# Constant matmuls into an unread bank, in TensorE's waits outside the cross attentions of a two-layer Perceiver kernel

## The chip, the cores and the metric

The kernel runs on one core of a Trainium2 chip. Its time is device microseconds of the whole program, the median of three executions. One of the executions was profiled; its trace gives the rows below. The five engines are TensorE (PE, and PEld for its weight loads), VectorE (DVE), ScalarE (ACT), GpSimd (POOL) and SyncE (SP, which only issues the DMAs). Each takes its instructions in order and waits on semaphores.

## The reference, cut to what matters

`x` is 8 sequences of 64 tokens of width 128 (512 tokens in all), `ctx_768` is 8 sequences of 1601 keys of width 96. Six blocks follow each other, each behind a layer norm, each added to `x`:

```
x = x + _L0_xattn_ref(_layernorm(x), ctx_768, ..., mask)   # cross attention, 16 heads of 64, 1601 keys
x = x + _L0_attn_ref(_layernorm(x), ...)                   # linear attention, 32 heads of 4, relu
x = x + _L0_ffn_ref(_layernorm(x), ...)                    # gated layer, quantized weights and activations
x = x + _L1_xattn_ref(_layernorm(x), ctx_768, ...)         # cross attention again, no mask
x = x + _L1_attn_ref(_layernorm(x), ...)                   # 64x64 attention with an erf in place of softmax
x = x + _L1_ffn_ref(_layernorm(x), ...)                    # 8 experts of 160 slots, and an overflow layer
```

The linear attention takes `vk = sum over tokens of v_pad k`, then `vk q / (sum k q + EPS)`. The quantized layer rounds its input, the two products, the gate after the sigmoid and the product of gate and up, each by a scale taken from the largest magnitude of the whole tensor:

```
def act_qdq(x):
    scale = jnp.maximum(jnp.max(jnp.abs(x)) / qmax, 1e-12)
    return jnp.clip(jnp.round(x / scale), -qmax - 1.0, qmax) * scale
```

So each rounding waits for a maximum over all tokens and columns.

## The kernel before, in words

Everything lives on one core, and each engine has one written-out stream of instructions (`block.tensor`, `block.vector` and so on); semaphores tie them together. No planner chooses an order: TensorE's is the order of the lines.

The two cross attentions (`pe_attention`, called with `att0` or `att0s` for layer 0 and with `att1` for layer 1) are the long stages. Keys are taken in 13 chunks of 128 for each of the 8 sequences, queries as 1024 rows (16 heads by 64). `pe_queries` (from L795 on) makes the queries of all heads by L806 and, between them, maxima of blocks of scores (L404), which VectorE reduces (L417). VectorE's `dve_round` turns the maxima into f16 (L539), TensorE transposes them (`pe_misc` with `("shift", 0, 0)`, L320), VectorE writes the shift into the query rows (L518), and then `pe_scores` (L336 to L338) makes the scores of the first two chunks. From there `pe_step` repeats: scores of the chunk after next, maxima of the next sequence, and the products with the values (L351 to L355), while ScalarE makes the exponentials and VectorE the low halves.

The stages between and behind them are short and hang on each other, with TensorE in only some of the links:

- `pe_rows_out` transposes the result of an attention back; VectorE adds it to `xs` (L708) and does the layer norm in `dve_ln` (L681 to L691), with one step on GpSimd (L697). TensorE then transposes the normed rows (`pe_rows_T`, L702).
- Linear attention: L1383 (queries), L1385 (keys and values), L1396 and L1400 (sums over tokens, of 64 partitions, and of one column), L1408 and L1412 (products with the queries). VectorE divides (L1142 to L1146), L1421 projects.
- Meanwhile weights are transposed: L742 for the next attention, L1431 for the quantized layer; `pe_absorb` (L758 and L761) multiplies them head by head.
- Quantized layer: L1441 and L1443 are the two products. `pe_scales` (L874, L876) passes a maximum through TensorE twice, with VectorE between, four times in all. VectorE and ScalarE do the rounding between; L1454 is the down product.
- After the second cross attention: L1465 puts a bias into bank 2, then layer norm `l4`, L1470 to L1475, L1481 (scores), the erf on VectorE, L1488, layer norm `l5`, L1493 and L1498 (router), and then the experts (`hidden`, L1511 to L1513, and `expert_out`, L1523 to L1525). In these stages GpSimd splits the experts' weights (L732).

PSUM has 8 banks of 512 f32 columns; `bank(k)` is bank k. `ch` is an SBUF tile of f16 constants and `ident16` its first 128 columns, the identity. `cf` holds the f32 constants. SyncE's DMA queue holds the loads of weights for later stages; the change touches none of them.

Of the kernel before, what the change touches and what calls it, by code (L numbers as in the profile page):

```python
# [35 lines left out]
HALF = 512  # L36
# [74 lines left out]
def chunk(c):  # L111

    return c * P, min(P, KEYS - c * P)
# [9 lines left out]
def perceiver(nc, a, out):  # L123
    ctx = ExitStack()
    with ctx:
# [5 lines left out]
        def sem(name):  # L131
            if name not in sems:
                sems[name] = ctx.enter_context(nc.semaphore(name))
            return sems[name]
# [36 lines left out]
        ch = sb("ch", [P, H_END], F16)  # L171
# [55 lines left out]
        def bank(k):  # L227
            return PS[:, k * HALF:(k + 1) * HALF]
# [7 lines left out]
        ident16 = ch[:, H_ID:H_ID + P]  # L236
# [182 lines left out]
        def pe_attention(pe, t):  # L419
            if t is att0:  # L420
                pe_absorb(pe, "w0", 1, (bank(2), bank(3)))
                pe.wait_ge(sem("abs"), 8)
                pe_heads(pe, t)
            pe_queries(pe, t)
            pe_misc(pe, t, ("shift", 0, 0))
            pe.wait_ge(sem("ql"), HEADS + (HEADS // 2 if t is att1 else 0))
            if t is att1:
                pe.wait_ge(sem("ql_act"), HEADS // 2)
            pe.wait_ge(*t.free(("shift", 0, 0)))
            for g in range(2):  # L430
                pe_scores(pe, t, g, 0)
                pe_scores(pe, t, g, 1).then_inc(t.sem("scores"), 1)
            if t is not att1:
                pe.wait_ge(sem("ctx_nl"), B)
            for g in range(B * t.n):
                pe_step(pe, t, g)
            ready = [slice(0, B - 2), slice(B - 2, B)]
            pe.wait_ge(*t.free(("rows", B - 2, 0)))
            pe.wait_ge(*t.free(("rows", B - 2, 1)))
            pe_heads_out(t, ready[0], range(HEADS))  # L440
            for half in range(2):
                pe_misc(pe, t, ("rows", B - 1, half))
            for half in range(2):
                pe.wait_ge(*t.free(("rows", B - 1, half)))
            pe_heads_out(t, ready[1], range(HEADS)).then_inc(sem("heads_p"), 1)
# [206 lines left out]
        att1 = Att("x1", list(range(NCH)), None)  # L652
# [20 lines left out]
        def nth(tag):  # L673

            return LNS.index(tag) + 1
# [23 lines left out]
        def pe_rows_T(pe, src, dst, done):  # L699

            for t in range(TILES):
                ins = nc.tensor.transpose(dst[:, t * P:(t + 1) * P], src[:, t, :], ident)  # L702
            ins.then_inc(done, 1)
# [29 lines left out]

        def layer(tag):
            return int(tag[1])

        def pe_weights_T(pe, tag, banks, first=0):

# [133 lines left out]
        def pe_scales(pe, n, count):  # L872
            pe.wait_ge(sem("g0"), count)
            nc.tensor.transpose(bank(7)[0:n, 0:P], gq[:, 0:n], ident).then_inc(sem("gT"), 1)  # L874
            pe.wait_ge(sem("g2"), count)
            nc.tensor.matmul(bank(7)[:, 256:256 + n], cf[0:n, C_ONE:C_ONE + P], gr[0:n, 1:1 + n],  # L876
                             start=True, stop=True).then_inc(sem("gB"), 1)
# [456 lines left out]
        def _(pe):  # L1334
# [5 lines left out]
            for b in range(B):  # L1340
# [3 lines left out]
                for c in range(TAILS):  # L1344
                    _, n = chunk(TAIL0 + c)
# [7 lines left out]
                             start=True, stop=True).then_inc(sem("gp_p"), 1)  # L1353
# [8 lines left out]
                             start=True, stop=True).then_inc(sem("differ"), 1)  # L1362
# [13 lines left out]
            pe.wait_ge(sem("mid"), 16 * 5)  # L1376
            pe_rows_T(pe, sraw, bank(2), sem("sT"))

            pe.wait_ge(sem("ln_rows"), nth("l1"))
            pe_rows_T(pe, yn, bank(0), sem("ln_T"))  # L1380
            pe.wait_ge(sem("yT1"), 1)
            pe.wait_ge(sem("sTs"), 2)
            nc.tensor.matmul(bank(1), qkvT[:, 0:D], yT[:, :], start=True, stop=True).then_inc(sem("lq"), 1)  # L1383
# [9 lines left out]
            for odd in range(2):  # L1393
                r = slice(S * odd, S * odd + S)
                for t in range(TILES):
                    ins = nc.tensor.matmul(bank(odd)[:, t * P:(t + 1) * P], kk[r, t, :], vv[r, t, :],  # L1396
                                           start=True, stop=True)
                ins.then_inc(sem("kv"), 1)
                for t in range(TILES):
                    ins = nc.tensor.matmul(bank(2 + odd)[:, t:t + 1], kk[r, t, :], cf[r, C_ONE:C_ONE + 1],  # L1400
                                           start=True, stop=True)
                ins.then_inc(sem("ks"), 1)
            pe.wait_ge(sem("kvm"), 2)
            for t in range(TILES):
                for odd in range(2):
# [3 lines left out]
                for odd in range(2):  # L1409
# [6 lines left out]
            pe_weights_T(pe, "w1", range(4))  # L1416
            nc.tensor.matmul(bank(6), ones1, rows1[:, 0:D].unsqueeze(1).to_broadcast([1, TILES, D]),
                             start=True, stop=True)
            pe.wait_ge(sem("rat"), 1)
            for t in range(TILES):  # L1420
                ins = nc.tensor.matmul(bank(6)[:, t * P:(t + 1) * P], tl[:, 512 + t * P:512 + (t + 1) * P], projT[:, :],  # L1421
# [13 lines left out]
            pe_rows_T(pe, yn, bank(6), sem("ln_T"))  # L1435
            pe.wait_ge(sem("fwTs"), 3)
            pe_scales(pe, 1, 1)
            pe.wait_ge(sem("fy"), 2)
            pe.wait_ge(sem("abs"), 8 + 4)
            for k in range(3):  # L1440
                nc.tensor.matmul(bank(k), ffT[:, k, :], yT[:, :], start=True, stop=True).then_inc(sem("fg"), 1)  # L1441
            for k in range(3):
                nc.tensor.matmul(bank(3 + k), ffT[:, 3 + k, :], yT[:, :], start=True, stop=True).then_inc(sem("fu"), 1)  # L1443
            pe_scales(pe, 2, 2)
            pe.wait_ge(sem("g_step"), 6)
            pe_absorb(pe, "w1", 1, MISC)
            pe.wait_ge(sem("abs"), 8 + 8)
            pe_scales(pe, 1, 3)
            pe_scales(pe, 1, 4)
            pe.wait_ge(sem("fo"), 1)  # L1450
            gs = tl[:, 1536:3072]
            for t in range(TILES):
                for k in range(FC):
# [2 lines left out]
            ins.then_inc(sem("y"), 1)  # L1456

            pe.wait_ge(sem("abs"), 8 * 1 + 8)
            pe.wait_ge(sem("ln_rows"), nth("l3"))
            pe_rows_T(pe, yn, bank(6), sem("ln_T"))  # L1460
            pe.wait_ge(sem("yT3"), 1)
# [2 lines left out]

            nc.tensor.matmul(bank(2), ones1, rows1[:, D:2 * D].unsqueeze(1).to_broadcast([1, TILES, D]),  # L1465
                             start=True, stop=True)
            pe.wait_ge(sem("ln_rows"), nth("l4"))
            pe_rows_T(pe, yn, bank(0), sem("ln_T"))
            pe.wait_ge(sem("hank"), 16)
# [4 lines left out]
            for t in range(TILES):  # L1474
                ins = nc.tensor.matmul(bank(2)[:, t * P:(t + 1) * P], yT[:, t * P:(t + 1) * P], wqk1[:, 1, :],  # L1475
                                       start=False, stop=True, skip_group_check=True)
            ins.then_inc(sem("sv"), 1)
            pe.wait_ge(sem("sqks"), 1)
            for t in range(TILES):
                c = slice(t * P, (t + 1) * P)  # L1480
                ins = nc.tensor.matmul(bank(3)[:, c], tq[:, 1536 + t * P:1536 + (t + 1) * P],  # L1481
                                       tq[:, 1024 + t * P:1024 + (t + 1) * P], start=True, stop=True)
            ins.then_inc(sem("sim"), 1)
            pe.wait_ge(sem("attn"), 1)
            pe.wait_ge(sem("fills"), 7)
            pe.wait_ge(sem("svr"), 1)
# [4 lines left out]

            o = bank(1)[:, 0:TILES * EXPERTS]
            nc.tensor.matmul(o, ones1, rows1[:, 2 * D:2 * D + EXPERTS].unsqueeze(1).to_broadcast([1, TILES, EXPERTS]), start=True, stop=True)  # L1493
            pe.wait_ge(sem("ln_rows"), nth("l5"))
            pe_rows_T(pe, yn, bank(0), sem("ln_T"))
            pe.wait_ge(sem("yT5"), 1)
            for t in range(TILES):
                ins = nc.tensor.matmul(o[:, t * EXPERTS:(t + 1) * EXPERTS], yT[:, t * P:(t + 1) * P], rw[:, :],  # L1498
# [113 lines left out]
```

## Time and profile before

| | us |
|---|---|
| median of 3 executions | 741.88 |
| lowest and highest | 740.83, 743.02 |
| the profiled execution | 740.95 |
| its span, first to last instruction | 739.1 |
| TensorE busy in the span | 617.7 (84%) |
| VectorE busy | 535.8 (72%) |
| ScalarE busy | 410.7 (56%) |
| GpSimd busy | 78.7 (11%) |
| mean granted TensorE clock | 0.916 of 2.4 GHz |

The span is cut into 40 slices of 18.5 us for the page's rows of digits. The granted clock has two levels in this trace: 1.00 is 2.4 GHz and 0.50 is 1.2 GHz. A stretch's clock is the mean over it. Busy time counts the instruction, not what it waits for; TensorE's matmuls overlap, so the sum of their durations is more than the time they take in a row, and start-to-start distances are read from the chain of waits. "idle before <-releaser" is the wait ahead of a group and what ended it.

### The profile page before, as it was taken

The page shows a single profiled execution, that of the slowest core. Times are in us where ns is not written, and L with a number is a line of the kernel's source. Part 1 is how long each engine was busy: PE and PEld are TensorE (multiplying, and loading weights), DVE is VectorE, ACT ScalarE, POOL GpSimd, SP SyncE. Part 2 cuts the span into 40 slices and gives each one's busy share as a digit, 9 for nine tenths or more (in the row PEclk, how much of TensorE's full clock was granted, in tenths as well). Part 3 has the DMA queues.
Part 4 walks back from the last instruction along what each step waited for, and adds up shares of the span by engine and source line. Part 5 has one row for each costly group of instructions (what it writes and reads, how often), then busy time and mean ns, then how long its engine had stood idle before and what let it go on. Part 6 is the DMA issues. An engine that isn't in the chain of part 4 may idle for free.

```text
span 739.1 us, 13450 instructions
## 1 busy us (share of the span) xinstructions
PE 617.7 (84%) x5565; PEld 392.2 (53%) x5565; DVE 535.8 (72%) x817; ACT 410.7 (56%) x503; POOL 78.7 (11%) x84
## 2 busy tenths in 40 slices
PE   3596899899697638798999999999999999346997
PEld 3242566576475433265666666665656676223332
DVE  4566978873435756689898888989898752465997
ACT  1353788786102404465767777676767882512553
POOL 2706700000000000000000000000000000820121
PEclk9798999999868658899999999999999999755999
DMA  9304200001400000000000000000000004400000
GB/s 230 49 1 120 73 1 3 1 2 35 110 3 0 1 0 0 0 2 2 1 2 1 2 2 1 2 2 1 2 1 2 2 2 126 131 1 0 2 0 15
DMA packets 25686, 17.21 MB, mean 23 GB/s; under 512 B 14084, under 2 KB 23556, under 8 KB 25604
## 3 DMA queue, kind: packets, MB, share of 16 engines
q1 hardware_dynamic: 25621, 16.30, 8.6%
q8 instruction: 46, 0.75, 0.4%
q14 instruction: 19, 0.16, 0.1%
HBM read 16.02 MB, written 0.26 MB: 22 GB/s over the span
## 4 chain that ended last, share of the span: by engine, by line
PE 59%; DVE 27%; issue 5%; ACT 4%; POOL 2%; DMA 1%; SPq 0%; DVEq 0%; ACTq 0%
DVE Pl L505 6%; PE PS L336 6%; PE PS L337 6%; PE PS L338 6%; PE PS L312 6%; PE PS L351 5%; PE PS L355 4%; PE PS L353 4%; PE PS L806 4%; PE PS L390 3%; DVE mx L513 3%; DVE Qh L518 2%; PE PS L326 2%; DVE rows L691 2%; DVE Ql L1293 1%
## 5 line engine op out<-in xcount | busy, mean ns | idle before, releaser
L505 DVE TENSOR_TENSOR Pl<-pool,Ph 128x1024 f16<-128x1024 f32 (+1 forms) x136 | 167.5, 1232 | 33.8 <-ACT Ph L463 33.1
L513 DVE TENSOR_REDUCE mx<-PS 128x1 f32<-128x401 f32 (+1 forms) x272 | 152.8, 580 | 39.4 <-PE PS L312 36.2
L454 ACT ACTIVATE pool<-PS 128x1024 f32<-128x1024 f32 (+1 forms) x136 | 139.0, 1022 | 65.6 <-PE PS L338 63.7
L463 ACT ACTIVATE Ph<-pool 128x1024 f16<-128x1024 f32 (+1 forms) x136 | 143.7, 1056 | 44.0 <-PE PS L355 42.9
L351 PE MATMUL PS<-ctxNh,Ph 128*128 128x97 f16 (+1 forms) x1088 | 157.1, 206 | 8.4 <-DVE pool L549 5.9
L355 PE MATMUL PS<-ctxNh,Pl 128*128 128x97 f16 (+1 forms) x1088 | 156.8, 207 | 0.0
L353 PE MATMUL PS<-ctxNl,Ph 128*128 128x96 f16 (+1 forms) x1088 | 156.4, 205 | 0.0
L351 PEld LDWEIGHTS PS<-ctxNh,Ph 128*128 128x128 f16 (+1 forms) x1088 | 105.8, 97 | 28.5 <-ACT Ph L463 10.5
L353 PEld LDWEIGHTS PS<-ctxNl,Ph 128*128 128x128 f16 (+1 forms) x1088 | 105.6, 97 | 12.9
L336 PE MATMUL PS<-Qh,ctxTh 104*128 104x512 f16 (+3 forms) x272 | 105.7, 389 | 2.8 <-DVE Qh L518 2.8
L355 PEld LDWEIGHTS PS<-ctxNh,Pl 128*128 128x128 f16 (+1 forms) x1088 | 105.6, 97 | 0.0
L337 PE MATMUL PS<-Ql,ctxTh 96*128 96x512 f16 (+1 forms) x272 | 105.4, 388 | 0.0
L338 PE MATMUL PS<-Qh,ctxTl 96*128 96x512 f16 (+1 forms) x272 | 104.6, 385 | 0.0
L312 PE MATMUL PS<-ctxTh,Qh 96*128 96x401 f16 (+1 forms) x272 | 92.0, 338 | 10.7 <-DVE mx L513 5.9
L312 PEld LDWEIGHTS PS<-ctxTh,Qh 96*128 96x128 f16 (+1 forms) x272 | 26.2, 96 | 46.0 <-DVE mx L513 17.3
L338 PEld LDWEIGHTS PS<-Qh,ctxTl 96*128 96x128 f16 (+1 forms) x272 | 27.6, 101 | 33.7 <-issue 2.5
L806 PE MATMUL PS<-rows,pool 128*96 128x512 f32 x64 | 36.3, 671 | 6.2 <-issue 5.5
L969 POOL MEMSET Ql<- 128x512 f32 x1 | 0.5, 524 | 353.6 <-ACT ctxNh L726 353.6
L1061 ACT ACTIVATE Ql<-PS,vcol 128x512 f32<-128x512 f32 x36 | 24.7, 687 | 23.5 <-PE PS L1513 17.9
L336 PEld LDWEIGHTS PS<-Qh,ctxTh 104*128 104x128 f16 (+3 forms) x272 | 27.4, 101 | 17.8 <-issue 5.6
L475 ACT ACTIVATE pool<-PS 96x512 f32<-96x512 f32 x32 | 18.7, 591 | 32.2 <-PE PS L326 31.6
L337 PEld LDWEIGHTS PS<-Ql,ctxTh 96*128 96x128 f16 (+1 forms) x272 | 27.6, 101 | 11.9 <-issue 1.9
(247 smaller groups left out, 821.7 us busy)
## 6 DMA issues: line engine op xcount, KB each, us to landing
pool<-in_ctx_dram SPq DMA_DIRECT2D x8, 432.0 KB, 3.7
ctxTh<-in_L_ffn_w_dram SPq DMA_DIRECT2D x12, 256.0 KB, 5.4
pool<-in_ctx_dram SPq DMA_DIRECT2D x8, 144.0 KB
pool<-in_L_xattn_Wq_dram SPq DMA_DIRECT2D x2, 512.0 KB, 4.5
pool<-in_L_xattn_Wo_dram SPq DMA_DIRECT2D x2, 512.0 KB, 9.3
ctxTl<-in_L_ffn_w_dram SPq DMA_DIRECT2D x4, 256.0 KB, 6.0
pool<-in_L_xattn_Wkv_dram SPq DMA_DIRECT2D x2, 384.0 KB, 8.7
ch<-in_ch_dram SPq DMA_DIRECT2D x1, 552.0 KB, 7.8
```

Of the source, the lines that this page charges most:

```text
L312: ins = nc.tensor.matmul(o[:, 0:n], Qh[0:t.mrows, b * ROWS + j * P:b * ROWS + (j + 1) * P], ctxTh[0:t.mrows, b * KPAD + k0:b * KPAD + k0 + n],
L336: nc.tensor.matmul(o, ctxTh[0:t.krows, at], Qh[0:t.krows, q], start=True, stop=False)
L337: nc.tensor.matmul(o, ctxTh[0:CD, at], Ql[0:CD, q], start=False, stop=False)
L338: ins = nc.tensor.matmul(o, ctxTl[0:CD, at], Qh[0:CD, q], start=False, stop=t.mask != "full")
L351: nc.tensor.matmul(o, Ph[0:n, q], ctxNh[0:n, at:at + CD + 1], start=(i == 0 and j % 4 == 0), stop=False, skip_group_check=True)
L353: nc.tensor.matmul(o[:, 0:CD], Ph[0:n, q], ctxNl[0:n, at:at + CD], start=False, stop=False, skip_group_check=True)
L355: ins = nc.tensor.matmul(o, Pl[0:n, q], ctxNh[0:n, at:at + CD + 1], start=False, stop=(i == t.n - 1), skip_group_check=True)
L454: nc.scalar.activation(P32[0:n, at], PS[0:n, at], ACT.Exp).then_inc(t.sem("exp"), 1)
L463: nc.scalar.activation(Ph[0:n, at], P32[0:n, at], ACT.Copy).then_inc(t.sem("p_high"), 1)
L505: nc.vector.tensor_tensor(Pl[0:n, at], P32[0:n, at], Ph[0:n, at], ALU.subtract).then_inc(t.sem("p_low"), 1)
L513: nc.vector.tensor_reduce(mx[:, b % 2, k:k + 1], o[:, 0:t.slices[k % t.ns][1]], X, ALU.max)\
L806: nc.tensor.matmul(bank(h % 4)[0:CD, :], Ah[:, h, :], yT[:, :], start=True, stop=True)\
```

## The change: what it does

A helper `pe_busy(o, n)` issues n matmuls with the identity as stationary operand and 512 columns of `ch` as moving operand, into the given bank. Nothing reads what they write, and each real matmul that uses the bank later starts its own accumulation (`start=True`) or its bank isn't used again before that. No semaphore is involved. Calls of it are put ahead of waits of TensorE: 15 and 2 around layer norm `l1`, 3 and 9 in the linear attention, 6, 7, 12, 22 and 9 in the quantized layer, 17 before `l3`, 6 and 5 before the first scores of the second cross attention, 50 before `l4`, 6 and 32 in the erf attention, 16 and 3 around `l5`; 220 in all. In `pe_attention` the transpose `("shift", 0, 0)` moves behind the wait on `ql`, and for `att1` behind the one on `ql_act` too. The stages ahead of the first cross attention, and the attentions' own loops, aren't touched.

```
--- before.py
+++ after.py
@@ -422,10 +422,13 @@
                 pe.wait_ge(sem("abs"), 8)
                 pe_heads(pe, t)
             pe_queries(pe, t)
-            pe_misc(pe, t, ("shift", 0, 0))
             pe.wait_ge(sem("ql"), HEADS + (HEADS // 2 if t is att1 else 0))
             if t is att1:
                 pe.wait_ge(sem("ql_act"), HEADS // 2)
+                pe_busy(bank(0), 6)
+            pe_misc(pe, t, ("shift", 0, 0))
+            if t is att1:
+                pe_busy(bank(0), 5)
             pe.wait_ge(*t.free(("shift", 0, 0)))
             for g in range(2):
                 pe_scores(pe, t, g, 0)
@@ -733,6 +736,11 @@
 
         def layer(tag):
             return int(tag[1])
+
+        def pe_busy(o, n):
+
+            for _ in range(n):
+                nc.tensor.matmul(o, ident16, ch[:, 0:HALF], start=True, stop=True)
 
         def pe_weights_T(pe, tag, banks, first=0):
 
@@ -1376,8 +1384,10 @@
             pe.wait_ge(sem("mid"), 16 * 5)
             pe_rows_T(pe, sraw, bank(2), sem("sT"))
 
+            pe_busy(bank(7), 15)
             pe.wait_ge(sem("ln_rows"), nth("l1"))
             pe_rows_T(pe, yn, bank(0), sem("ln_T"))
+            pe_busy(bank(7), 2)
             pe.wait_ge(sem("yT1"), 1)
             pe.wait_ge(sem("sTs"), 2)
             nc.tensor.matmul(bank(1), qkvT[:, 0:D], yT[:, :], start=True, stop=True).then_inc(sem("lq"), 1)
@@ -1400,6 +1410,7 @@
                     ins = nc.tensor.matmul(bank(2 + odd)[:, t:t + 1], kk[r, t, :], cf[r, C_ONE:C_ONE + 1],
                                            start=True, stop=True)
                 ins.then_inc(sem("ks"), 1)
+            pe_busy(bank(7), 3)
             pe.wait_ge(sem("kvm"), 2)
             for t in range(TILES):
                 for odd in range(2):
@@ -1416,6 +1427,7 @@
             pe_weights_T(pe, "w1", range(4))
             nc.tensor.matmul(bank(6), ones1, rows1[:, 0:D].unsqueeze(1).to_broadcast([1, TILES, D]),
                              start=True, stop=True)
+            pe_busy(bank(7), 9)
             pe.wait_ge(sem("rat"), 1)
             for t in range(TILES):
                 ins = nc.tensor.matmul(bank(6)[:, t * P:(t + 1) * P], tl[:, 512 + t * P:512 + (t + 1) * P], projT[:, :],
@@ -1435,18 +1447,23 @@
             pe_rows_T(pe, yn, bank(6), sem("ln_T"))
             pe.wait_ge(sem("fwTs"), 3)
             pe_scales(pe, 1, 1)
+            pe_busy(bank(3), 6)
             pe.wait_ge(sem("fy"), 2)
             pe.wait_ge(sem("abs"), 8 + 4)
             for k in range(3):
                 nc.tensor.matmul(bank(k), ffT[:, k, :], yT[:, :], start=True, stop=True).then_inc(sem("fg"), 1)
             for k in range(3):
                 nc.tensor.matmul(bank(3 + k), ffT[:, 3 + k, :], yT[:, :], start=True, stop=True).then_inc(sem("fu"), 1)
+            pe_busy(bank(6), 7)
             pe_scales(pe, 2, 2)
             pe.wait_ge(sem("g_step"), 6)
             pe_absorb(pe, "w1", 1, MISC)
             pe.wait_ge(sem("abs"), 8 + 8)
+            pe_busy(bank(6), 12)
             pe_scales(pe, 1, 3)
+            pe_busy(bank(6), 22)
             pe_scales(pe, 1, 4)
+            pe_busy(bank(6), 9)
             pe.wait_ge(sem("fo"), 1)
             gs = tl[:, 1536:3072]
             for t in range(TILES):
@@ -1456,6 +1473,7 @@
             ins.then_inc(sem("y"), 1)
 
             pe.wait_ge(sem("abs"), 8 * 1 + 8)
+            pe_busy(bank(7), 17)
             pe.wait_ge(sem("ln_rows"), nth("l3"))
             pe_rows_T(pe, yn, bank(6), sem("ln_T"))
             pe.wait_ge(sem("yT3"), 1)
@@ -1464,6 +1482,7 @@
 
             nc.tensor.matmul(bank(2), ones1, rows1[:, D:2 * D].unsqueeze(1).to_broadcast([1, TILES, D]),
                              start=True, stop=True)
+            pe_busy(bank(5), 50)
             pe.wait_ge(sem("ln_rows"), nth("l4"))
             pe_rows_T(pe, yn, bank(0), sem("ln_T"))
             pe.wait_ge(sem("hank"), 16)
@@ -1475,12 +1494,14 @@
                 ins = nc.tensor.matmul(bank(2)[:, t * P:(t + 1) * P], yT[:, t * P:(t + 1) * P], wqk1[:, 1, :],
                                        start=False, stop=True, skip_group_check=True)
             ins.then_inc(sem("sv"), 1)
+            pe_busy(bank(5), 6)
             pe.wait_ge(sem("sqks"), 1)
             for t in range(TILES):
                 c = slice(t * P, (t + 1) * P)
                 ins = nc.tensor.matmul(bank(3)[:, c], tq[:, 1536 + t * P:1536 + (t + 1) * P],
                                        tq[:, 1024 + t * P:1024 + (t + 1) * P], start=True, stop=True)
             ins.then_inc(sem("sim"), 1)
+            pe_busy(bank(5), 32)
             pe.wait_ge(sem("attn"), 1)
             pe.wait_ge(sem("fills"), 7)
             pe.wait_ge(sem("svr"), 1)
@@ -1491,8 +1512,10 @@
 
             o = bank(1)[:, 0:TILES * EXPERTS]
             nc.tensor.matmul(o, ones1, rows1[:, 2 * D:2 * D + EXPERTS].unsqueeze(1).to_broadcast([1, TILES, EXPERTS]), start=True, stop=True)
+            pe_busy(bank(5), 16)
             pe.wait_ge(sem("ln_rows"), nth("l5"))
             pe_rows_T(pe, yn, bank(0), sem("ln_T"))
+            pe_busy(bank(5), 3)
             pe.wait_ge(sem("yT5"), 1)
             for t in range(TILES):
                 ins = nc.tensor.matmul(o[:, t * EXPERTS:(t + 1) * EXPERTS], yT[:, t * P:(t + 1) * P], rw[:, :],
```

## Rows read from the trace of the kernel before

**Rows 1.** The page: granted clock in 40 slices, and the chain's shares.

```profile
PEclk9798999999868658899999999999999999755999
...
PE 59%; DVE 27%; issue 5%; ACT 4%; POOL 2%; DMA 1%; SPq 0%; DVEq 0%; ACTq 0%
```

**Rows 2.** Busy time by stretches: stretch, length, five engines, PEclk, DMA share, GB/s.

```profile
198.80:208.90 10.10, 6.50 (x14) 3.91 (x14) 3.13 (x15) 1.25 (x3) 1.01 (x1) 0.50 0.49 113
209.00:212.30 3.30, 2.72 (x28) 2.72 (x29) 1.92 (x5) 0.00 (x0) 0.00 (x0) 1.00 0.00 0
212.40:219.20 6.80, 6.01 (x29) 5.93 (x29) 1.14 (x2) 0.00 (x0) 0.00 (x0) 0.50 0.01 2
...
226.10:229.40 3.30, 3.30 (x20) 3.26 (x18) 2.11 (x10) 1.71 (x4) 0.51 (x1) 0.50 0.00 0
...
246.60:273.80 27.20, 13.37 (x60) 11.86 (x61) 17.86 (x23) 8.30 (x8) 0.00 (x0) 0.50 0.00 1
...
308.00:314.70 6.70, 6.48 (x16) 2.39 (x17) 1.30 (x2) 3.21 (x4) 0.00 (x0) 0.50 0.00 0
315.00:610.00 295.00, 284.66 (x3286) 188.48 (x3284) 253.33 (x359) 214.63 (x215) 0.00 (x0) 1.00 0.01 2
639.10:680.00 40.90, 15.77 (x58) 11.22 (x59) 24.81 (x50) 5.21 (x9) 13.34 (x8) 0.50 0.00 0
```

**Rows 3.** Chain of waits, linear attention: start, us, piece.

```profile
205.58 3.43 PE PS L1385 x8
...
210.73 0.45 PE PS L1400 x5
...
212.10 1.15 PE PS L1400 x8
...
214.02 1.22 PE PS L1408 x4
...
219.42 0.45 PE PS L1408 x4
```

**Rows 4.** Timeline from 200 to 285 us: start, us, group, wait ahead.

```profile
201.71 1.11 PE L702 MATMUL PS<-cf,rows 128*128 128x128 f32 x4 [4.11 <-DVE rows L691]
...
229.94 1.11 DVE L691 TENSOR_SCALAR rows<-xs,mv,rstd 128x128 f32<-128x128 f32 x4 [1.13 <-POOL rstd L697]
...
232.90 0.67 PE L702 MATMUL PS<-cf,rows 128*128 128x128 f32 x4
...
236.42 4.45 PE L1441 MATMUL PS<-rows,pool 128*128 128x512 f32 x6 [1.76 <-DVE rows L1158]
...
240.71 2.74 PE L1443 MATMUL PS<-rows,pool 128*128 128x512 f32 x6
...
269.07 5.20 PE L1454 MATMUL PS<-pool,Ql 128*128 128x128 f32 x24 [2.56 <-DVE Ql L1193]
...
280.67 4.48 PE L806 MATMUL PS<-rows,pool 128*96 128x512 f32 x6 [0.69 <-ACT rows L1037]
```

**Rows 5.** Chain of waits, first scores of the second cross attention.

```profile
310.09 0.43 PE PS L337
...
315.23 0.22 PE PS L337
```

**Rows 6.** Chain of waits after the second cross attention.

```profile
651.29 2.09 PE PS L1473 x2
...
656.58 2.09 PE PS L1481 x8
...
675.57 1.87 PE PS L1498 x8
677.44 0.44 PE PS L1511
```

**Rows 7.** TensorE's waits from 618 to 685 us: total, times, longest.

```profile
PE PS L702 <- DVE rows L691: 16.8, 2, 12.9
PE PS L1488 <- DVE Ql L1252: 8.5, 1, 8.5
```

More of the change, by code:

```diff
@@ L424, in pe_attention @@
             pe_queries(pe, t)
-            pe_misc(pe, t, ("shift", 0, 0))
             pe.wait_ge(sem("ql"), HEADS + (HEADS // 2 if t is att1 else 0))
@@ L428, in pe_attention @@
                 pe.wait_ge(sem("ql_act"), HEADS // 2)
+                pe_busy(bank(0), 6)
+            pe_misc(pe, t, ("shift", 0, 0))
+            if t is att1:
+                pe_busy(bank(0), 5)
             pe.wait_ge(*t.free(("shift", 0, 0)))
@@ L735, in layer, with pe_busy @@
             return int(tag[1])
+        def pe_busy(o, n):
+            for _ in range(n):
+                nc.tensor.matmul(o, ident16, ch[:, 0:HALF], start=True, stop=True)
         def pe_weights_T(pe, tag, banks, first=0):
@@ L1377, in _ @@
             pe_rows_T(pe, sraw, bank(2), sem("sT"))
+            pe_busy(bank(7), 15)
             pe.wait_ge(sem("ln_rows"), nth("l1"))
             pe_rows_T(pe, yn, bank(0), sem("ln_T"))
+            pe_busy(bank(7), 2)
             pe.wait_ge(sem("yT1"), 1)
@@ L1402, in _ @@
                 ins.then_inc(sem("ks"), 1)
+            pe_busy(bank(7), 3)
             pe.wait_ge(sem("kvm"), 2)
@@ L1418, in _ @@
                              start=True, stop=True)
+            pe_busy(bank(7), 9)
             pe.wait_ge(sem("rat"), 1)
@@ L1437, in _ @@
             pe_scales(pe, 1, 1)
+            pe_busy(bank(3), 6)
             pe.wait_ge(sem("fy"), 2)
@@ L1443, in _ @@
                 nc.tensor.matmul(bank(3 + k), ffT[:, 3 + k, :], yT[:, :], start=True, stop=True).then_inc(sem("fu"), 1)
+            pe_busy(bank(6), 7)
             pe_scales(pe, 2, 2)
@@ L1447, in _ @@
             pe.wait_ge(sem("abs"), 8 + 8)
+            pe_busy(bank(6), 12)
             pe_scales(pe, 1, 3)
+            pe_busy(bank(6), 22)
             pe_scales(pe, 1, 4)
+            pe_busy(bank(6), 9)
             pe.wait_ge(sem("fo"), 1)
@@ L1458, in _ @@
             pe.wait_ge(sem("abs"), 8 * 1 + 8)
+            pe_busy(bank(7), 17)
             pe.wait_ge(sem("ln_rows"), nth("l3"))
@@ L1466, in _ @@
                              start=True, stop=True)
+            pe_busy(bank(5), 50)
             pe.wait_ge(sem("ln_rows"), nth("l4"))
@@ L1477, in _ @@
             ins.then_inc(sem("sv"), 1)
+            pe_busy(bank(5), 6)
             pe.wait_ge(sem("sqks"), 1)
@@ L1483, in _ @@
             ins.then_inc(sem("sim"), 1)
+            pe_busy(bank(5), 32)
             pe.wait_ge(sem("attn"), 1)
@@ L1493, in _ @@
             nc.tensor.matmul(o, ones1, rows1[:, 2 * D:2 * D + EXPERTS].unsqueeze(1).to_broadcast([1, TILES, EXPERTS]), start=True, stop=True)
+            pe_busy(bank(5), 16)
             pe.wait_ge(sem("ln_rows"), nth("l5"))
             pe_rows_T(pe, yn, bank(0), sem("ln_T"))
+            pe_busy(bank(5), 3)
             pe.wait_ge(sem("yT5"), 1)
```

## The prediction

> **What bounds the kernel now.** I read the page first. Its clock row says that TensorE ran at its upper level nearly everywhere and at less in slices 2, 4, 11 to 17 and 35 to 37; its chain of waits says that TensorE holds 59% of what sets the end and VectorE 27% [rows 1]. Then the busy time by stretches, cut where the granted clock steps: 0.50 is 1.2 GHz, 1.00 is 2.4 GHz [rows 2]. The reader should see three things there. The 295 us of the second cross attention run at 1.00 throughout. The stages between and after the attentions fall to 0.50 for long: 10.1, 6.8, 3.3, 27.2, 6.7 and 40.9 us are shown (two more, 236.3 to 239.6 and 277.3 to 284.0, look alike), some 105 us in all. And inside these stretches TensorE is busy for only part: 13.4 of 27.2 us, 15.8 of 40.9 us. The rest is VectorE, ScalarE or GpSimd time that TensorE waits for, and its clock can't change that. So the change can win only the half of TensorE's time that lies on the chain in low-clock stretches. Last I read the chain and TensorE's timeline in those stretches for that time [rows 3 to 6], and the waits, for the room that the constants have [rows 4, 7].
>
> **What the change adds.** 220 matmuls of 128x128 by 512 columns in f16, with no semaphore and a destination nobody reads. The nearest row is L337, 512 columns of f16 over 96 partitions: 0.22 us from start to start at the upper level and 0.43 us at the lower [rows 5]. So 220 x 0.22 = 48 us of TensorE time in waits, if the clock is up. Every group stands ahead of a wait, so it costs nothing while it is shorter than that wait. At 0.22 us: 15 take 3.3 of a 4.1 us wait before L702, 3 take 0.66 of the 0.77 us between L1400's end at 213.25 and L1408 at 214.02, 6 take 1.3 of 1.76 us before L1441, 9 take 2.0 of 2.56 us before L1454, 50 take 11.0 of 12.9 us, 32 take 7.0 of 8.5 us [rows 3, 4, 7]. All fit, with 0.1 to 1.9 us to spare. At 0.43 us none does: 6.45 in 4.1, 1.3 in 0.77, 2.6 in 1.76, 3.9 in 2.56, 21.5 in 12.9, 13.8 in 8.5. These six groups, 115 of the 220, would run over by 2.35 + 0.5 + 0.8 + 1.3 + 8.6 + 5.3 = 18.9 us. The cover is thus the clock itself: if that is gone, an overrun delays the next real matmul.
>
> **What it moves.** In the last attention the transpose of the maxima (L320) now stands behind the waits on `ql` and `ql_act` and six constants. Its own wait is for a rounding that VectorE does after all its `ql` work in program order, and the last `ql_act` is long done by then. I cost it at nothing; the upper end is one constant at 0.22 us, the lower end 0. No DMA and no other engine's order changes.
>
> **What the clock gives back**, term by term, each as the row at 0.50 less the same shape at 1.00.
> - Linear attention, entry. L702's four transposes took 1.11 us and take 0.67 at the upper level: 0.44 [rows 4]. L1383 is two matmuls of the shape of L1441, six of which took 4.45 us mostly low, against 2.74 for L1443's six: per matmul 0.86 to 0.43, so 0.85 for two. L1385's eight took 3.43 us on the chain [rows 3]; halved 1.7. VectorE copies each pair in step behind it, which could keep some: 1.4 to 1.7. Sum 3.0.
> - L1400: eight in 1.15 us against five in 0.45: 8 x 0.09 = 0.72, so 0.4 [rows 3].
> - L1408 and L1412: 32 matmuls from 214.02 to 220.33 = 6.3 us; at the upper level four take 0.45, so 3.6 + 0.2. Gain 2.5 [rows 3].
> - Weight transposes and the head products, 226.1 to 229.4: 3.3 us of busy TensorE at the low level, half is 1.65 [rows 2]. What is late next is the layer norm's rows, ready at 231.05 (L691 starts 229.94 and takes 1.11), against the transposes that use them at 232.90 [rows 4]. So at most 1.85 is free there and 1.65 fits; ScalarE copies between the products, so the other end is 0.8. I take 1.5.
> - L1441: 4.45 - 2.6 = 1.85 [rows 4].
> - L1454: 24 in 5.20 us; at 0.45 per four 2.7: 2.5 [rows 3, 4].
> - Layer norm before the attention (L702 again) 0.44; L806's first six, 4.48 us against 2.6: 1.9 [rows 4].
> - First scores: 6.5 us of busy time low in 308.0 to 314.7 [rows 2], 15 matmuls of 0.43 that would be 0.22 [rows 5]: at most 3.1. ScalarE's exponentials start when half are done and then hold the pace, so at least the first six count, 1.3. I take 2.0.
> - Late stages: two layer norms 0.88; L1473, 2.09 for two against 1.04: 1.0; L1481 and L1488, 2.09 each for eight against 1.05: 2.0; L1498 and the first experts' L1511 to L1513, 1.87 + 6 x 0.43 = 4.4 us low [rows 6], of which half would be 2.2, but VectorE's routing steps come between, so 1.3. Sum 5.2.
>
> Together 3.0 + 0.4 + 2.5 + 1.5 + 1.85 + 2.5 + 2.35 + 2.0 + 5.2 = 21.3 us. The small matmuls of the quantization's scales are left out; they add a few tenths.
>
> **What has to come off.** This is the gain if the clock never falls. I don't expect that. Between 209.0 and 212.3 TensorE is busy for 2.72 of 3.30 us, the clock is 1.00, and it falls all the same at 212.4 [rows 2]: L1396 uses 64 partitions and L1400 writes one column, so a busy engine was not enough. The change puts only 3 constants there, behind that work. If the clock falls, L1408's 2.5 are lost and the three constants run over by 0.5: 3.0 off. And the gaps between the scale steps of the quantized layer are only partly filled; 27.2 us low in the trace of before [rows 2]. I allow one fall there, ahead of the 9 constants: 1.3 of overrun and, say, a fifth of L1454's term, 1.8 in all, which lies between nothing and 1.3 + 2.5. 21.3 - 3.0 - 1.8 = 16.5 us.
>
> The profiled execution took 740.95 us with a span of 739.1; the median of the three timed is 741.88, a spread of 2.2 us. 740.95 - 16.5 = 724.4; against the median it would be 725.4. I predict 724.5 us.
>
> A rule that speaks against one term: the Trainium skill, "TensorE: Matmul & The Clock Gate", Part 4 on the PE-mode transpose, says that transposes don't count for the clock gate in the way matmuls do. By it the clock could not rise over a run of transposes, and the fourth term would fall away: 726.0 instead of 724.5. The trace has the case: from 226.1 to 229.4 TensorE was busy without a gap, mostly with transposes of weights, and the clock stepped from 0.50 to 1.00 at its end. So this trace doesn't agree, and the term stays.
>
> **Rivals.**
> - *All of it.* The clock stays up in every filled stretch: 740.95 - 21.3 = 719.7. For it: each group fits its wait at the upper level. Against it: the fall at 212.4 with a busy engine. 0.18.
> - *Half of it.* The parts of a wait left bare (1.9 us before the late L702, 1.5 before L1488, the gaps around the scales) are enough for a fall in half of the stretches, and the constants lift the clock only near their end: half of 21.3 is 10.6, less some 2 us of overruns: 732. For it: before the change even a wait of 1.76 us (before L1441) came with a fall. Against it: what the stretches before had in those waits was nothing at all. 0.20.
 Price: 18.9 us for the six groups, and the other 105 in proportion 17.3: 36 us, so 777; with the clock up for a part of each, about 750. It decides as soon as more than about half of the constants run low, since then the overruns exceed what the rest gives back. Against it: the identity is also the operand of the transposes at 226.1 to 229.4, and the clock rose over them. 0.07.
> - *Nothing.* The TensorE time in these stretches is paid for, and VectorE's chain takes its place at once: 741. Against it: in the chain the low-clock matmuls stand themselves, back to back with short VectorE pieces [rows 3, 6]. 0.05.
> - The forecast, 721 to 728: 0.50.
>
> What a measurement of this kernel can tell from no change is about 0.3%, 2.2 us. Faster 0.50 + 0.18 + 0.20 = 0.88, same 0.05, slower 0.07. The range: 718 holds the first rival with its unknowns, 733 holds the second; outside lie the slow side's 0.07, the 0.05 of nothing and a few hundredths below.
>
> **What would show it.** Clock 1.00 over 198.8 to 208.9 and over the stage that was 639.1 to 680.0; L1385's eight in 1.7 us; L1454's 24 in 2.7; L1473's two near 1.05; the 50 constants ending about 1.9 us before L702. A low stretch should remain over L1408. The low stretches before the first attention, which the change doesn't touch, should stay. I am wrong if constants show 0.43 us spacing over whole groups, if the wait on VectorE before L702 or L1488 is gone, or if the clock is up and the stages still take as long, because a VectorE or ScalarE wait grew by what TensorE lost.

## The result and the profile after

| us | before | changed |
|---|---|---|
| median | 742.45 | 723.78 |
| lowest and highest | 740.83, 743.46 | 722.19, 726.27 |
| profiled execution, its span | 740.95, 739.1 | 722.19, 720.4 |
| mean granted clock | 0.916 | 0.981 |
| TensorE busy | 617.7 | 646.4 |

The ratio is 0.975, with a 95% interval of 0.9726 to 0.9774, over four executions each. I had predicted 724.5 us (718 to 733). TensorE is busier by 29 us and the kernel is 18.7 us shorter. A fourth execution, of 743.46 us, moved the median of the kernel before from 741.88 to 742.45. The changed kernel's profiled execution is the shortest of the four and the one with the highest mean clock; the other three have 0.973 to 0.976.

The first view is the page of the changed kernel, the rows that answer to [rows 1], and the group of the constants from its costliest groups. `pe_busy` is L743 there; lines behind it have moved down (L702 is now L705, L806 is L814, L1454 is L1471).

```profile
PEclk9898999999999799999999999999999999999999
...
PE 59%; DVE 27%; issue 5%; ACT 5%; POOL 2%; DMA 1%; SPq 0%; DVEq 0%; ACTq 0%
...
L743 PE MATMUL PS<-ch 128*128 128x512 f16 x220 | 53.2, 395 | 0.7 <-ACT Bh L796 0.7
```

In the clock row, the dips in slices 11 to 17 and 35 to 37 are gone but for the one in slice 14. The next view is the busy time by stretches, cut where the clock steps in the changed kernel (columns as in [rows 2]):

```profile
198.80:208.90 10.10, 8.40 (x51) 5.54 (x50) 4.58 (x20) 1.25 (x3) 1.01 (x1) 1.00 0.48 115
209.00:214.40 5.40, 5.37 (x46) 4.74 (x45) 1.47 (x3) 0.00 (x0) 0.00 (x0) 1.00 0.00 0
239.10:249.20 10.10, 8.25 (x29) 5.05 (x28) 7.08 (x6) 7.19 (x8) 0.00 (x0) 0.50 0.00 0
249.30:259.40 10.10, 7.60 (x36) 3.42 (x35) 7.51 (x13) 0.92 (x1) 0.00 (x0) 1.00 0.00 0
259.60:262.90 3.30, 3.30 (x12) 2.19 (x11) 1.48 (x2) 0.00 (x0) 0.00 (x0) 0.50 0.02 5
263.00:600.00 337.00, 323.09 (x3471) 206.55 (x3471) 281.12 (x403) 235.39 (x246) 1.01 (x1) 1.00 0.01 1
621.00:664.00 43.00, 36.71 (x187) 18.33 (x187) 29.55 (x67) 11.12 (x17) 17.64 (x10) 1.00 0.03 8
```

Behind the first attention 13.4 us remain at 0.50, both stretches in the quantized layer; [rows 2] had some 105. The last stages, 40.9 us low before, are at 1.00 throughout. What that does to single groups stands in TensorE's timeline of the changed kernel, in the order of [rows 4]:

```profile
201.74 0.66 PE L705 MATMUL PS<-cf,rows 128*128 128x128 f32 x4 [0.87 <-DVE rows L694]
...
225.37 0.66 PE L705 MATMUL PS<-cf,rows 128*128 128x128 f32 x4
...
228.87 2.84 PE L1454 MATMUL PS<-rows,pool 128*128 128x512 f32 x6 [0.36 <-DVE rows L1166]
...
245.54 4.58 PE L743 MATMUL PS<-ch 128*128 128x512 f16 x12 [0.68 <-ACT Bh L796]
249.96 0.27 PE L882 MATMUL PS<-cf,gq 128*1 128x128 f32 x1
...
261.45 3.54 PE L1471 MATMUL PS<-pool,Ql 128*128 128x128 f32 x24
264.83 3.83 PE L743 MATMUL PS<-ch 128*128 128x512 f16 x17
...
270.88 2.81 PE L814 MATMUL PS<-rows,pool 128*96 128x512 f32 x6 [0.69 <-ACT rows L1045]
...
295.12 0.22 PE L320 MATMUL PS<-ch,m 128*8 128x128 f16 x1 [0.41 <-DVE m L542]
...
622.73 10.96 PE L743 MATMUL PS<-ch 128*128 128x512 f16 x50
635.68 0.66 PE L705 MATMUL PS<-cf,rows 128*128 128x128 f32 x4 [1.99 <-DVE rows L694]
...
651.01 1.16 PE L1509 MATMUL PS<-Ql 128*128 128x128 f32 x8 [1.59 <-DVE Ql L1260]
```

Three things are to be read here. Where the wait note stands behind a real matmul that follows constants ("0.87 <-DVE rows L694"), the constants ended inside the wait and cost nothing: the 50 left 1.99 us bare, and the 32 ahead of L1509 left 1.59. Where it is missing, as at L882 at 249.96, they ran over or ended just as the wait did. And the first product of the quantized layer (L1454 here, L1441 before) took 2.84 us for its six matmuls against 4.45. The overrun at L882 is seen from VectorE's side of the same trace:

```profile
246.19 1.75 DVE L1188 TENSOR_REDUCE gq<-Ql 128x1 f32<-128x1536 f32 x1
...
250.27 0.28 DVE L869 TENSOR_REDUCE gr<-PS 1x1 f32<-1x128 f32 x1 [2.33 <-PE PS L882]
```

The maximum was there at 247.94, and VectorE waited 2.33 us for L882, which on the scale ahead of this one took 0.36: 2.0 us lost.

### The profile page after: what moved, and what is told of

Read it like the earlier page. It is cut to its first block, busy times and chain, and to the rows that moved or that the text cites. A ratio compares the mean times of both kernels' runs of the same rounds, so it can differ in the third digit from the quotient of the medians.

```text
span 720.4 us, 13888 instructions
## 1 busy us (share of the span) xinstructions
PE 646.4 (90%) x5785; PEld 400.7 (56%) x5785; DVE 534.5 (74%) x817; ACT 409.7 (57%) x503; POOL 78.4 (11%) x84
## 4 chain that ended last, share of the span: by engine, by line
PE 59%; DVE 27%; issue 5%; ACT 5%; POOL 2%; DMA 1%; SPq 0%; DVEq 0%; ACTq 0%
DVE Pl L508 7%; PE PS L336 6%; PE PS L337 6%; PE PS L338 6%; PE PS L312 6%; PE PS L351 5%; PE PS L355 5%; PE PS L353 4%; PE PS L814 4%; DVE mx L516 3%; PE PS L390 3%; DVE Qh L521 2%; PE PS L326 2%; DVE rows L694 2%; DVE Ql L1301 2%
## 5 line engine op out<-in xcount | busy, mean ns | idle before, releaser
L743 PE MATMUL PS<-ch 128*128 128x512 f16 x220 | 53.2, 395 | 0.7 <-ACT Bh L796 0.7
L814 PE MATMUL PS<-rows,pool 128*96 128x512 f32 x64 | 33.5, 625 | 6.1 <-issue 5.4
L478 ACT ACTIVATE pool<-PS 96x512 f32<-96x512 f32 x32 | 18.7, 591 | 32.2 <-PE PS L326 31.6
L743 PEld LDWEIGHTS PS<-ch 128*128 128x128 f16 x220 | 21.4, 101 | 27.3 <-issue 5.3
```

Of the source, the lines that this page charges most:

```text
L743: nc.tensor.matmul(o, ident16, ch[:, 0:HALF], start=True, stop=True)
```

## Where the 18.7 us come from

Starts of the same TensorE groups in the two traces, and the time from one to the next:

| from, to (lines of before) | before | changed | saved |
|---|---|---|---|
| L702 at `l1` to L702 at `l2` | 201.71 to 232.90 = 31.19 | 201.74 to 225.37 = 23.63 | 7.56 |
| to the end of L1454 | 274.27: 41.37 | 264.99: 39.62 | 1.75 |
| to L806 | 280.67: 6.40 | 270.88: 5.89 | 0.51 |
| to L320 | 306.59: 25.92 | 295.12: 24.24 | 1.68 |
| to the heads' product L390 | 618.26: 311.67 | 604.42: 309.30 | 2.37 |
| to the end of the span | 739.1: 120.8 | 720.4: 116.0 | 4.9 |

The end of L1454 is the start of its group plus its time (269.07 + 5.20; in the changed kernel, where it is L1471, 261.45 + 3.54). The start of L390's 32 is read from the chain of waits in both kernels.

## The experiments

Each ran beside the kernel before on the same chip. Times are medians, ratios to the kernel before with their 95% interval.

**No constants, only the moved transpose.** The edit takes every `pe_busy(...)` call out and leaves `pe_misc(pe, t, ("shift", 0, 0))` behind the waits.

> All 220 constant matmuls are taken out; only the move of the transpose of the maxima behind the waits on ql stays. Theory (all of the gain is the clock): the time of before, 742.4 us, within 0.3%, clock 0.916. Rival (the moved transpose gives or costs something by itself): 740 or 745, with L320 later or earlier than in the kernel before against the rounding on VectorE (L539).

741.57 us against 742.33, ratio 0.9995 (0.997 to 1.002), clock 0.918. The interval holds 1, so the move is worth nothing that can be measured, as I had costed it; the gain is the constants'.

**Only the late constants.** One line stands for the twelve that are taken out.

```
-            pe_busy(bank(7), 15)        # and 2, 3, 9, 6, 7, 12, 22, 9, 17, and the 6 and 5 of att1
```

> Only the 107 constants after the second cross attention (50, 6, 32, 16, 3) stay; the 113 before it are out. Theory (each stage gives back its own low-clock time): of the 18.7 us that the two profiled spans differ by, 4.9 lie behind the second attention (from the head products on), so 742.4 - 4.9 = 737.5 us, clock near 0.94. Rival (the stages share the gain, since the clock carried into the attention helps it over its whole length): more than 2 us off that.

738.58 us, ratio 0.9945 (0.9914 to 0.9976): 3.8 us less than before, 1.1 us short of 737.5. Its profile has a fall of 3.4 us at 668.0, late in its last stages, and from L390 (619.84) to the end of its span (736.6) it takes 116.8 us where the changed kernel took 116.0. The fall lies over the 16 constants behind L1496, and from L1496 to the late L702 it takes 6.58 us where the changed kernel takes 5.71: these 0.9 us are most of what is missing. So the last stages pay for themselves. From L320 to L390 it takes 311.5 us, as the kernel before (311.67), so nothing here points to a gain that the stages share.

**Constants on one partition.**

```
-                nc.tensor.matmul(o, ident16, ch[:, 0:HALF], start=True, stop=True)
+                nc.tensor.matmul(o, ident16[0:1, :], ch[0:1, 0:HALF], start=True, stop=True)
```

> The 220 constants use one partition of both operands instead of 128; their columns and their order are the same. The question is what makes the clock fall over L1396 and L1400 in the kernel before, where TensorE was busy. If the number of partitions at work counts, the constants no longer hold the clock: it falls in the waits as before, the constants run at 0.43 us and overrun, 15 before L702 by 2.3 us, 50 by 8.6, 32 by 5.3, and the time is above 750 us, up to 777. If only time in use or columns count, 723.8 us, as the changed kernel.

766.8 us, ratio 1.0325 (1.0265 to 1.0385). Stretches at 0.50 in its trace, and the groups of late constants:

```profile
250.10:284.20 34.10, 31.86 (x104) 17.62 (x104) 17.57 (x22) 8.30 (x8) 0.00 (x0) 0.50 0.00 0
649.50:707.40 57.90, 57.83 (x162) 24.62 (x160) 26.23 (x52) 5.79 (x10) 13.28 (x8) 0.50 0.00 1
```

```profile
646.77 18.91 PE L743 MATMUL PS<-ch 1*128 1x512 f16 x50
665.61 1.11 PE L705 MATMUL PS<-cf,rows 128*128 128x128 f32 x4
...
675.80 13.83 PE L743 MATMUL PS<-ch 1*128 1x512 f16 x32
689.55 2.08 PE L1509 MATMUL PS<-Ql 128*128 128x128 f32 x8
```

TensorE is busy for 57.83 of 57.9 us and the clock stays at 0.50 all the same. The 50 constants take 18.9 us and the 32 take 13.8, so L705 and L1509 have no wait left: they are late by the overrun. This is the spacing and the overruns that the rival "slower" foresaw. It cost 24 us, not the 36 of my full price, because the clock was up for a part of the groups.

**Constants on 64 partitions** (the same edit with `[0:64, :]`).

> The constants use 64 partitions instead of 128, as L1396, L758 and L761 do; columns and counts are the same. With one partition the clock fell in the waits and the time was 766.8 us. If partitions count in proportion, 64 are not enough in waits that are only partly filled: falls in most of them and overruns, 740 us or more. If there is only a threshold near zero, 724 us as with 128.

747.35 us, ratio 1.0067 (1.0033 to 1.0102): slower than before by 0.7%, little but clear of the noise. The clock fell at 635.3, 0.5 us behind the start of the late 50, and stayed down for 27.4 us; the 50 took 21.07 us. So the edit counts by degrees: 128 partitions give 0.975, 64 give 1.007, 1 gives 1.033, with the same columns and the same number of instructions. What these two runs don't separate is the partitions from the products that aren't zero: fewer rows of the identity also mean fewer ones in it, and no run changes one without the other. The fall at 212.4 in the kernel before [rows 2], behind 64 partitions of real data (L1396) and the one-column sums, speaks for the partitions without settling it.

**Half of each group** (25 for 50, 16 for 32, 8 for 15, and so on; rounded up these are 114, not the 112 of the expectation).

> Each group has half its constants (25 for 50, 16 for 32, 8 for 15, and so on), 112 in all. Theory (a wait left bare brings the clock down): the long waits of 12.9 and 8.5 us now have 7.5 and 5 us bare behind the constants, so the clock falls there and in most of the waits of the quantized layer, and the time is between 730 and 738 us. Rival (a few matmuls are enough, wherever in the wait): 724 us or a little less, since fewer constants also overrun less (the 12 in the quantized layer by 2.0 us in the changed kernel).

731.75 us, ratio 0.9849 (0.9795 to 0.9903): inside the expected 730 to 738. The waits left bare show it:

```profile
630.01 5.57 PE L743 MATMUL PS<-ch 128*128 128x512 f16 x25
642.94 1.12 PE L705 MATMUL PS<-cf,rows 128*128 128x128 f32 x4 [7.37 <-DVE rows L694]
...
651.02 3.62 PE L743 MATMUL PS<-ch 128*128 128x512 f16 x16
659.67 2.07 PE L1509 MATMUL PS<-Ql 128*128 128x128 f32 x8 [5.04 <-DVE Ql L1260]
```

With 7.4 and 5.0 us bare, L705 takes 1.12 again and L1509 2.07, as in the kernel before; with 1.99 and 1.59 us bare they took 0.66 and 1.16 in the changed kernel.

**The group of 12 cut to 5.**

> Only the group of 12 in the quantized layer is cut, to 5. In the changed kernel those 12 ran from 245.54 to 250.1, mostly at 0.43 us, and ended 2.0 us after VectorE's maximum (L1188, done at 247.94). Theory A (a pure overrun): the clock still falls near L769 but the wait now ends with VectorE, 2.0 us back, about 721.8 us. Theory B (the 12 are what lifts the clock again for the scales and for L1471): it stays down longer, the 22 behind run at 0.43 us, 9.4 us in a wait of some 6.1, and the time is 725 us or more.

724.1 us, ratio 0.9753 (0.9727 to 0.978). The times don't tell it from the changed kernel; its profile does, and gives both theories a part. The overrun is gone: L882 starts at 251.13, right behind the maximum that ends at 251.07. But the clock, down at 242.4, came up only at 255.9, and the 22 took 6.57 us instead of 4.92, which ran over their wait by 0.2 us. From L705 at `l2` to the end of L1471 it takes 228.50 to 265.78 = 37.3 us, 2.3 less than the changed kernel's 39.6. The profiled execution is 1.3 us longer all the same, and its trace shows why: it reached L705 at `l1` 3.1 us later (204.86 against 201.74), behind stages that the edit doesn't touch, and the clock fell once more at 638.5, over L1492 and L1494, so that L705 to L1501 took 6.23 us instead of 5.68. For its other executions no trace shows where the 2.3 us went.

**The quantized layer's constants spread out.**

```
             nc.tensor.transpose(bank(7)[0:n, 0:P], gq[:, 0:n], ident).then_inc(sem("gT"), 1)
+            pe_busy(bank(3 if count == 1 else 6), 2)
...
             pe_scales(pe, 2, 2)
+            pe_busy(bank(6), 2)
             pe.wait_ge(sem("g_step"), 6)
-            pe_absorb(pe, "w1", 1, MISC)
+            pe_absorb(pe, "w1", 1, MISC, range(3))
+            pe.wait_ge(sem("gate"), 1)
+            pe_busy(bank(0), 4)
+            pe_absorb(pe, "w1", 1, MISC, range(3, 4))
+            pe_busy(bank(0), 3)
             pe.wait_ge(sem("abs"), 8 + 8)
-            pe_busy(bank(6), 12)
+            pe_busy(bank(6), 10)
...
-            pe_busy(bank(6), 22)
+            pe_busy(bank(6), 25)
```

> The quantized layer's constants are spread: 2 between the two halves of each scale, 2 behind the second scale, 4 and 3 around the last part of L769 and 10 for the 12 behind it, 25 for 22. If the fall at 239.1 comes from gaps and half-used partitions around L769, the clock stays at 1.00 from L1454 to L1471, the overrun of 2.0 us is gone and L1471 takes 2.7 us and not 3.35: 723.8 - 2.0 - 0.7 = 721.1 us, and its spread is smaller. If the fall has another cause, more constants at the low level overrun more: 725 us or above.

724.51 us, ratio 0.9768 (0.9742 to 0.9794): no gain in time, 3.4 us above what I expected. The stretches of its profile:

```profile
208.70:215.60 6.90, 6.90 (x32) 6.22 (x31) 1.82 (x3) 0.00 (x0) 0.00 (x0) 0.51 0.00 0
215.70:265.00 49.30, 44.10 (x258) 26.18 (x257) 32.56 (x51) 14.14 (x21) 1.01 (x1) 1.00 0.00 1
```

```profile
228.26 0.65 PE L705 MATMUL PS<-cf,rows 128*128 128x128 f32 x4
...
262.11 2.94 PE L1477 MATMUL PS<-pool,Ql 128*128 128x128 f32 x24 [0.51 <-DVE Ql L1202]
264.89 3.83 PE L743 MATMUL PS<-ch 128*128 128x512 f16 x17
...
652.48 5.28 PE L743 MATMUL PS<-ch 128*128 128x512 f16 x16
657.59 0.60 PE L705 MATMUL PS<-cf,rows 128*128 128x128 f32 x4
```

In the quantized layer it did what it should: the clock is 1.00 over all of it, from L705 at 228.26 to the end of L1477 at 265.05 = 36.8 us, 2.8 less. But in this execution the clock fell at 208.7, behind L1410, where the changed kernel's profile had no fall, and L705 to L705 took 26.57 us instead of 23.63: the 2.9 us were lost there. That is the fall that I had taken 3.0 us off for. A second one came at 652.7 over the 16 constants: they took 5.28 us instead of 3.63, and L705 started 0.9 us behind VectorE's rows, which were there at 656.70.

**Constants ahead of the first attention too** (18 behind the wait on `ctx_tl`; 5, 8 and 5 around the last maxima and the first scores of `att0s`).

> The changed kernel with constants in the two low stretches ahead of the first attention's loop too: 18 before the queries (wait of 5.4 us), 5, 8 and 5 around its last maxima. Theory (same mechanism everywhere): L814's first eight, 5.19 us with the clock low for 3.1 of them, give 1.5, and the first scores 1.3 to 1.8: 723.8 - 3 = 720.8 us, clock 0.99 or above. Rival (the start is bound by DMAs and GpSimd's key splits, which the clock can't help): 723.8 us.

722.34 us (717.95 to 725.61), ratio 0.972 (0.967 to 0.9771), 1.5 us above what I expected. Of the two low stretches there 3.4 us are left, at 70.7. L815's first eight take 3.67 us against 5.19, and from them to the transpose of the maxima (L320) it takes 34.15 to 60.96 = 26.8 us against 34.54 to 63.10 = 28.6, so the stage gives back 1.8 us. The start of the transposes behind the first attention, 194.79 against 196.57, says less by itself: it was at 199.69 in the version with the 12 cut to 5, whose code is the same up to there. The interval overlaps that of the changed kernel, so the time alone settles nothing. The clock fell elsewhere: at 207.3 over the one-column sums, so that L706 to L706 took 26.56 us, and at 623.7 over the late 50:

```profile
623.61 12.65 PE L744 MATMUL PS<-ch 128*128 128x512 f16 x50
636.57 0.66 PE L706 MATMUL PS<-cf,rows 128*128 128x128 f32 x4 [0.30 <-DVE rows L695]
```

They took 1.7 us more than the 10.96 of the changed kernel, and the spare of 1.99 us just held them.

**All of it together** (the spread, the constants at the start), with 54, 35 and 25 for 50, 32 and 22, two constants ahead of L1406, and the one-column sums of L1410 made 64 columns wide:

```
-                    ins = nc.tensor.matmul(bank(2 + odd)[:, t:t + 1], kk[r, t, :], cf[r, C_ONE:C_ONE + 1],
+                    ins = nc.tensor.matmul(bank(2 + odd)[:, 64 * t:64 * t + 64], kk[r, t, :], cf[r, C_ONE:C_ONE + 64],
...
-                src = bank(2 + odd)[:, 0:4].unsqueeze(2).to_broadcast([P, 4, P])
+                src = bank(2 + odd)[:, 0:256:64].unsqueeze(2).to_broadcast([P, 4, P])
```

> The changed kernel with everything that the runs so far point to: the spread of the quantized layer (there the clock stayed up), the constants before the first attention, 54 and 35 for 50 and 32, 2 more ahead of L1406, and the one-column sums of L1410 over 64 columns of ones instead of one (same weight loads, so about 0.09 us each still), because the clock fell there in two of three profiled executions and L1419 and L1423 then cost 2.9 us more. Theory (falls come where full-width work is thin, and which of them happens differs between executions): fewer falls in the profile, 2.0 + 1.3 + about 2 us less than the changed kernel on the same chip, 718.5 us, with a narrower spread. Rival (the remaining falls can't be steered, the gains of spread and start cancel): within 2 us of the changed kernel.

717.8 us (716.54 to 720.42), ratio 0.9666 (0.9646 to 0.9687), five executions. It is the fastest version here, 0.7 us below what I expected, but its times lie no closer together than those of the changed kernel beside it (3.9 us against 3.4), where I had expected a narrower spread. Of its parts only the spread and the start ran alone, and both moved the median by little; which part gave how much isn't shown. The profiled execution is the longest of the five:

```profile
203.00:264.00 61.00, 55.36 (x330) 34.35 (x328) 38.07 (x66) 15.39 (x24) 1.01 (x1) 1.00 0.02 4
264.00:600.00 336.00, 321.82 (x3483) 205.69 (x3481) 281.07 (x402) 237.11 (x247) 1.01 (x1) 1.00 0.01 2
620.40:623.80 3.40, 3.40 (x9) 1.14 (x9) 1.60 (x9) 3.27 (x4) 3.40 (x2) 0.51 0.01 4
```

```profile
620.73 13.37 PE L744 MATMUL PS<-ch 128*128 128x512 f16 x54
633.93 0.60 PE L706 MATMUL PS<-cf,rows 128*128 128x128 f32 x4
```

The wider sums took 0.84 us for eight against 0.79, so they were nearly free. L706 to L706 took 23.7 us, the quantized layer 36.8 us: both at their best in one execution. But at 620.4 the clock fell for 3.4 us, the 54 constants had less spare than the 50, and L706 started 0.4 us behind VectorE's rows, which were there at 633.51. And one profile can't show that the falls at L1410 are gone for good.

**The changed kernel once more**, on the same chip.

> The changed kernel once more, unaltered, on the same chip as the version with all additions. Theory: a median near 724 us with single times spread over some 4 us, since the clock's falls come at other places in each execution; its profile should have low stretches at other places than 239.1 to 249.2 and 259.5 to 263.0. Rival (falls are fixed by the instructions): the same two stretches again, within a few tenths of a us of their place in the program.

725.08 us (722.16 to 725.51), ratio 0.9757 (0.9734 to 0.9781), 7.3 us above the version before this. Its low stretches behind the first attention:

```profile
209.60:213.00 3.40, 3.40 (x14) 2.72 (x15) 1.08 (x2) 0.00 (x0) 0.00 (x0) 0.50 0.00 0
240.30:250.60 10.30, 8.53 (x34) 5.62 (x31) 7.41 (x6) 7.16 (x8) 0.00 (x0) 0.50 0.00 0
260.80:264.20 3.40, 3.40 (x12) 2.13 (x11) 1.68 (x2) 0.00 (x0) 0.00 (x0) 0.50 0.02 5
```

Both sides were right in part. The two falls in the quantized layer came back at the same place in the program: L769 starts 1.2 us ahead of the fall in one trace and 0.9 us ahead in the other. The one at 209.6 is new: the same instructions, a busy TensorE, once with a fall and once without.

## Why the prediction was right, step by step

The forecast of 724.5 us lies 0.7 us from the median, closer than its parts deserve. It was counted down from 740.95, the profiled execution of the kernel before, and the four executions have a median of 742.45; a gain of 16.5 us from there is 726.0. The measured gain is 18.7 us, in the medians and in the spans of the two profiles, so it was 2.2 us more than I gave it. The mechanism held step by step:

- *Each group fits its wait while the clock is up.* Shown: of the 17 groups only two ran over by an amount that shows, the 12 and the 9 behind it, both at least in part with the clock low. Two groups of 3, ahead of L1419 and L1521, left no wait behind them either. The spare of 1.9 us that I worked out for the 50 was 1.99, and for the 32 it was 1.59 against 1.5.
- *Entry, L1400, L1408 and the transposes: 3.0 + 0.4 + 2.5 + 1.5 = 7.4 us.* Measured 7.56. L1385's stretch gave the upper end of its 1.4 to 1.7, so VectorE behind it kept nothing that mattered.
- *L1441 1.85, L1454 2.5, one fall in the quantized layer 1.8: 2.55 net.* Measured 1.75. I had allowed one fall, over the 9, at 1.8 us. There were two. The one at 259.6 lay where I had put it: the 9 ran over by 0.3 us, and L1454 gave 1.85 instead of 2.5, since it began at the low level (3.35 us on the chain). The one at 239.1 I hadn't priced: it stayed down over the 12 constants, which ran over by 2.0 us. So the term was too small, 1.8 us for some 2.95, while the kind of loss was the one foreseen.
- *Layer norm and L806: 2.35.* Measured 0.51 + 1.68 = 2.19.
- *First scores: 2.0, at most 3.1.* Measured 2.37 up to the end of the attention: what ScalarE and VectorE took over early on wasn't given back in 309 us.
- *Late stages: 5.2.* Measured 4.9.
- *3.0 off for a fall behind L1400.* The profiled execution had none, which is why its 18.7 us are more than my 16.5. The fall was there in the second trace of the changed kernel (24.9 us for the stage that took 23.6 without it and 31.2 before the change), and at its full price in the spread version, 2.9 us, and in the one with constants at the start. So it comes in some executions only. How often isn't measured; a median gain of 18.7 us says that 3.0 us was too much. 21.3 less the 2.0 of overrun and the 0.65 of L1454 is 18.65. That this meets the measured 18.7 is partly luck: L1441, the layer norm, the late stages and the overrun of the 9 fell short by some 1.2 us more, and the first scores, the entry and the small matmuls of the scales, which I had left out, gave some 1.3 us more.
- *The rule on transposes* of the Trainium skill ("TensorE: Matmul & The Clock Gate", Part 4: the PE-mode transpose). The fourth term, which would have fallen away by it, was measured within the 7.56 us. That term was taken with the clock already up, so it tests the row and not the rule.
- *Late stages, what I didn't foresee.* The late constants don't hold the clock in every execution. Of the seven traces that have them in full, two have no fall there (both of the changed kernel), and five have one of 3.4 us: at 668.0, 638.5, 652.7, 623.7 and 620.4. Each cost between nothing and 0.9 us.
- *The slower rival* named the products with zero as its reason. That isn't so for the change as it is: the identity on 128 partitions held the clock. But the point where it turns was real, one edit away: 64 partitions make the change a small loss.

What stays open: why the fall behind L1410 comes in some executions (three traces have it, those of the spread version, of the version with constants ahead of the first attention, and of the repeat; two have none, the first profile and the version with the 12 cut to 5; but for the added constants of the second, all have the same instructions up to there). In the traces the clock steps at other moments from one execution to the next, while the work before it is the same. Neither what sets those moments nor the share of executions was measured.

## What to carry to other kernels

Take from the trace what each low-clock stretch holds on the chain, halve only that, and compare it with the waits. Fill a wait with matmuls at full width, 128 partitions and 512 columns, to about two microseconds of its end at the fast spacing. In the three groups here that can be compared, a fall of 3.4 us made the group 1.65 to 1.7 us longer: a spare of 1.99 us took that up, one of 0.66 us (the 16 constants) didn't. The same count at the slow spacing is the price if the clock stays down. Look for the thin places between (half-width products, one-column sums, two short waits in a row) and try a few constants there: in the quantized layer they gave its stage 2.8 us, though the median didn't move by it. Judge by the stage's time in several profiles, since the falls differ from one execution to the next.

## What the runs showed of the hardware

- The granted clock depends on what TensorE's matmuls use of their operands, not only on whether it is busy: with the same 220 matmuls of 512 columns the mean clock was 0.981 on 128 partitions, 0.929 on 64 and 0.900 on one, and on one partition it stayed at 1.2 GHz through 57.9 us in which TensorE was busy for 57.83. The partitions changed and with them the number of products that aren't zero; the runs don't tell the two apart. The rival that I had written down named zeros alone.
- An identity in f16 as stationary operand, whose products are nearly all zero, holds 2.4 GHz: 10.96 us of constants at 0.22 us spacing (621 to 664 at 1.00) in both traces of the changed kernel. In two other traces the group in that place spent its first 3 us or so at the low level (12.65 us for 50, 13.37 for 54).
- The 7 constants ahead of L882 took 1.68 us on one partition and 1.67 on 128: TensorE's time doesn't shrink with the partitions, only its hold on the clock does.
